# Delta-rule attention and mixture of experts on one core: the chunk's output as v - (1 - g beta) w

### Which function is being tuned?

```python
k = k / maximum(norm(k), 1e-12);  beta = sigmoid(x @ W_beta.T)
v = (x @ W_write.T) * beta;       k_beta = k * beta
A = inverse(I + tril(k_beta k^T * L, -1))
def step(S, (k_i, v_i, kcd_i)):        # v_i = A v, kcd_i = A (k_beta * decay)
    attn = tril(k_i k_i^T * L)
    v_new = v_i - kcd_i @ S
    o_i = (k_i * de) @ S + attn @ v_new
    S = chunk_total_decay * S + (k_i * dw)^T @ v_new
out = out + o @ W_read.T
```

### Which lines change?

Since keys read and write alike, the read state plus attention times new values equals v - (1 - g beta) w, where w is the solved value ahead of the scaling by beta and g is the squared length of the scaled key (1, or less for a row near zero). VectorE makes the factor `kept` = 1 - g beta (`keep_share`) and multiplies w by it into `o`, beside the new values; GpSimd subtracts that from `v` (`make_o`). The output matmuls, ScalarE's copy `take_ks` and VectorE's add `take_o` go; `values_left` reads the state from the PSUM bank.

```diff
+            def make_o(tile):                                  # GpSimd
+                n, s = no(tile), tile[1]
+                pool.wait_ge(u_d, n + 1)
+                pool.tensor_tensor(o[:, s % 2, :], v[:, s, :], o[:, s % 2, :], ALU.subtract).then_inc(o_d, 1)
...
                 for tile in prep:
                     keys(tile)
+                for tile in scan:
+                    make_o(tile)
                 for tile in place:
                     scatter(tile)
...
-            def take_ks(tile):                                 # ScalarE
...
-                act.activation(o[:, b, :], stage[b][:, :], ACT.Copy).then_inc(KS_d, 1)
...
             def key_norms(tile):                               # VectorE
+                dve.tensor_scalar(own[:, s, :], ss[:, s, :], 1e24, 1.0, ALU.mult, ALU.min).then_inc(own_d, 1)
                 dve.tensor_scalar(ss[:, s, :], ss[:, s, :], 1e-24, None, ALU.max).then_inc(ssm_d, 1)
...
+            def keep_share(tile):
...
+                dve.tensor_tensor(own[:, s, :], own[:, s, :], beta[:, s, :], ALU.mult).then_inc(ownb_d, 1)
+                dve.wait_ge(ownb_d, n + 1)
+                dve.tensor_scalar(kept[:, s, :], own[:, s, :], -1.0, 1.0, ALU.mult, ALU.add).then_inc(kept_d, 1)
...
             def values_left(tile):
-                dve.wait_ge(KS_d, n + 1)
+                dve.wait_ge(KS_p, n + 1)
...
-                dve.tensor_tensor(vleft[:, s % 2, :], v[:, s, :], o[:, s % 2, :], ALU.subtract).then_inc(vleft_d, 1)
-            def take_o(tile):
...
-                dve.tensor_tensor(o[:, b, :], o[:, b, :], stage[b][:, :], ALU.add).then_inc(o_d, 1)
+                dve.tensor_tensor(vleft[:, s % 2, :], v[:, s, :], stage[s % 2][:, :], ALU.subtract).then_inc(vleft_d, 1)
...
             def new_values(tile):
                 dve.tensor_tensor(heads(vnew[:, s % 2, :]), heads(stage2[s % 2][:, :]), per_head(beta[:, s, :]), ALU.mult).then_inc(vnew_d, 1)
+                dve.wait_ge(kept_d, n + 1)
+                need(dve, OT_p, n - 1)
+                dve.tensor_tensor(heads(o[:, s % 2, :]), heads(stage2[s % 2][:, :]), per_head(kept[:, s, :]), ALU.mult).then_inc(u_d, 1)
...
-                each(scan[a], take_o, new_state)
+                each(scan[a], new_state)
...
                 each(prep, attention)
+                each(prep, keep_share)
...
-            def outputs(tile):                                 # TensorE
...
-                    last = nc.tensor.matmul(stage[s % 2][:, col(i)], attnT[:, s, col(i)], vnew[:, s % 2, col(i)], start=True, stop=True)
...
-                each(scan[a], outputs, state_update)
+                each(scan[a], state_update)
                 h(1, 0)
-                each(scan[b], outputs, state_update)
+                each(scan[b], state_update)
```

More of the change, by code:

```diff
@@ L190, in attention_and_routing @@
         beta = sb("beta", [P, 4, H])
+        own = sb("own", [P, 4, H])
+        kept = sb("kept", [P, 4, H])
         attnT = sb("attnT", [P, 4, D])
@@ L250, in attention_and_routing @@
         (st_d, mv_d, veps_d, rstd_d, h_d, ss_d, ssm_d, rn_d, k_d, kdw_d, xh_d, hT_p, hThi_d, hT_d, kT_p, kT_d, kdeT_d,
-         v_p, v_d, eb_p, ebh_d, ebs_d, eb_d, eb1_d, beta_d, G_p, attnT_d, U_d, Um_d, KS_p, KS_d, vleft_d, V_p, vnew_d, O_p, o_d, OT_p, oThi_d, oT_d, S_p, S_d,
+         v_p, v_d, eb_p, ebh_d, ebs_d, eb_d, eb1_d, beta_d, own_d, ownb_d, kept_d, G_p, attnT_d, U_d, Um_d, KS_p, vleft_d, V_p, vnew_d, u_d, o_d, OT_p, oThi_d, oT_d, S_p, S_d,
          OP_p, x2_d, st2_d, mv2_d, veps2_d, rstd2_d, h2n_d, HT_p, h2T_d, L_p, lmax_d, nmax_d, ex_d, rsum_d, score_d,
@@ L256, in attention_and_routing @@
                 "st_d mv_d veps_d rstd_d h_d ss_d ssm_d rn_d k_d kdw_d xh_d hT_p hThi_d hT_d kT_p kT_d kdeT_d "
-                "v_p v_d eb_p ebh_d ebs_d eb_d eb1_d beta_d G_p attnT_d U_d Um_d KS_p KS_d vleft_d V_p vnew_d O_p o_d OT_p oThi_d oT_d S_p S_d "
+                "v_p v_d eb_p ebh_d ebs_d eb_d eb1_d beta_d own_d ownb_d kept_d G_p attnT_d U_d Um_d KS_p vleft_d V_p vnew_d u_d o_d OT_p oThi_d oT_d S_p S_d "
                 "OP_p x2_d st2_d mv2_d veps2_d rstd2_d h2n_d HT_p h2T_d L_p lmax_d nmax_d ex_d rsum_d score_d "
@@ L493, in take_v @@
                 act.wait_ge(v_p, n + 1)
-                need(act, vleft_d, n - 3)
+                need(act, o_d, n - 3)
                 act.activation(v[:, s, :], first[s % 2][:, :], ACT.Copy).then_inc(v_d, 1)
@@ L510, in take_ZT @@
                 act.activation(ZT[:, s % 2, :], inv[s % 2][:, :], ACT.Copy).then_inc(ZT_d[l], 1)
-            def take_ks(tile):
-                n, b = no(tile), tile[1] % 2
-                act.wait_ge(KS_p, n + 1)
-                need(act, OT_p, n - 1)
-                act.activation(o[:, b, :], stage[b][:, :], ACT.Copy).then_inc(KS_d, 1)
             def take_oT(tile):
@@ L544, in slot @@
                 a, b = slice(0, 1), slice(1, 2)
-                each(scan[a], take_ks)
                 each(inverse, take_ZT1)
-                each(scan[b], take_ks)
                 each(prep[a], squares)
@@ L633, in sigmoid @@
                 dve.wait_ge(eb_d, n + 1)
-                need(dve, vnew_d, n - 3)
+                need(dve, u_d, n - 3)
                 dve.tensor_scalar(eb[:, s, :], eb[:, s, :], 1.0, None, ALU.add).then_inc(eb1_d, 1)
@@ L637, in sigmoid @@
                 dve.reciprocal(beta[:, s, :], eb[:, s, :]).then_inc(beta_d, 1)
+            def keep_share(tile):
+                n, s = no(tile), tile[1]
+                dve.wait_ge(beta_d, n + 1)
+                dve.wait_ge(own_d, n + 1)
+                dve.tensor_tensor(own[:, s, :], own[:, s, :], beta[:, s, :], ALU.mult).then_inc(ownb_d, 1)
+                dve.wait_ge(ownb_d, n + 1)
+                dve.tensor_scalar(kept[:, s, :], own[:, s, :], -1.0, 1.0, ALU.mult, ALU.add).then_inc(kept_d, 1)
             def attention(tile):
@@ L641, in attention @@
                 dve.wait_ge(G_p, n + 1)
-                need(dve, O_p, n - 3)
+                need(dve, U_d, n - 3)
                 dve.tensor_tensor(heads(attnT[:, s, :]), heads(first[s % 2][:, :]), decay_t[:, :, :], ALU.mult).then_inc(attnT_d, 1)
@@ L665, in values_left @@
                 n, s = no(tile), tile[1]
-                dve.wait_ge(KS_d, n + 1)
+                dve.wait_ge(KS_p, n + 1)
                 dve.wait_ge(v_d, n + 1)
                 need(dve, V_p, n - 1)
-                dve.tensor_tensor(vleft[:, s % 2, :], v[:, s, :], o[:, s % 2, :], ALU.subtract).then_inc(vleft_d, 1)
-            def take_o(tile):
-                n, b = no(tile), tile[1] % 2
-                dve.wait_ge(O_p, n + 1)
-                dve.tensor_tensor(o[:, b, :], o[:, b, :], stage[b][:, :], ALU.add).then_inc(o_d, 1)
+                dve.tensor_tensor(vleft[:, s % 2, :], v[:, s, :], stage[s % 2][:, :], ALU.subtract).then_inc(vleft_d, 1)
             def new_values(tile):
@@ L823, in slot @@
                 horners(1, 0)
-                each(scan[a], take_o, new_state)
+                each(scan[a], new_state)
                 horners(1, 1)
-                each(scan[b], take_o, new_state)
+                each(scan[b], new_state)
                 each(scan[a], low_oT)
@@ L972, in corrected_values @@
                 last.then_inc(V_p, 1)
-            def outputs(tile):
-                n, s = no(tile), tile[1]
-                pe.wait_ge(vnew_d, n + 1)
-                for i in range(H):
-                    last = nc.tensor.matmul(stage[s % 2][:, col(i)], attnT[:, s, col(i)], vnew[:, s % 2, col(i)], start=True, stop=True)
-                last.then_inc(O_p, 1)
             def transpose_o(tile):
@@ L989, in state_update @@
                 n, s = no(tile), tile[1]
+                pe.wait_ge(vnew_d, n + 1)
+                pe.wait_ge(u_d, n + 1)
+                pe.wait_ge(kdw_d, n + 1)
                 for i in range(H):
```

### Where does the old version spend its time?

One profiled execution on the slowest core, in us unless ns is written; L12 is line 12 of the kernel. 1 busy time (PEld: TensorE's weight loads), 2 busy tenths in 40 slices (PEclk: granted clock), 3 DMA queues, 4 the chain that ended last, 5 costly groups with the idle time before them and its releaser, 6 DMA issues.

```text
span 5824.6 us, 137298 instructions
## 1 busy us (share of the span) xinstructions
PE 5600.2 (96%) x34948; PEld 5200.9 (89%) x34949; DVE 2554.7 (44%) x5543; ACT 1839.7 (32%) x3614; POOL 3173.7 (54%) x2320
## 2 busy tenths in 40 slices
PE   8999999999996799999999999999999999999998
PEld 7888888888885799999999999999999999999998
DVE  6888888888887222222222222222222222222222
ACT  3222222222221333333333333333333333333333
POOL 4566556565655455455555555555555555555554
PEclk9999999999998899999999999999999999999999
DMA  2001010101000454555455555545555555454554
GB/s 79 31 27 33 22 33 22 33 22 33 27 29 23 126 108 106 120 106 121 106 122 109 118 110 116 112 106 119 109 114 114 111 117 108 104 122 105 122 110 101
DMA packets 258543, 503.60 MB, mean 86 GB/s; under 512 B 118434, under 2 KB 118691, under 8 KB 249700
## 3 DMA queue, kind: packets, MB, share of 16 engines
q0 software_dynamic: 138640, 287.15, 26.5%
q1 hardware_dynamic: 119764, 214.95, 11.1%
HBM read 320.47 MB, written 181.48 MB: 86 GB/s over the span
## 4 chain that ended last, share of the span: by engine, by line
PE 67%; issue 0%; DMA 0%; ACT 0%; DVE 0%; ACTq 0%; SPq 0%; POOL 0%; POOLq 0%
PE bank L1501 20%; PE bank L1503 20%; PE bank L1502 20%; PE bank L1495 4%; PE bank L1522 3%; DMA slot_b<-slots 0%; DMA xg<-h_rows,slot_b 0%; ACTq L1434 0%; POOL out L1392 0%; DVE xlo L1309 0%; ACT xhi L1448 0%; ACT y L1464 0%; SPq L1264 0%; ACTq L1433 0%; DVE hlo L1319 0%
## 5 line engine op out<-in xcount | busy, mean ns | idle before, releaser
L1501 PE MATMUL bank<-whi,xhi 128*128 x4352 | 1515.1, 348 | 10.4 <-issue 6.0
L1502 PE MATMUL bank<-wlo,xhi 128*128 x4352 | 1467.2, 337 | 0.0
L1503 PE MATMUL bank<-whi,xlo 128*128 x4352 | 1467.1, 337 | 0.0
L1392 POOL DMA_INDIRECT out<-y,slot_b x544 | 866.0, 1592 | 926.3 <-DMA out<-y,slot_b 632.0
L1385 POOL DMA_INDIRECT xg<-h_rows,slot_b x549 | 546.1, 995 | 859.5 <-DMA slot_b<-slots 446.2
L1314 DVE TENSOR_TENSOR hm<-sg,bank 128x384 f32<-128x384 f32 x544 | 301.4, 554 | 1619.5 <-ACT sg L1453 1619.5
L1319 DVE TENSOR_TENSOR hlo<-bank,hhi 128x384 fp32r<-128x384 f32 x544 | 303.3, 558 | 1295.8 <-ACT hhi L1458 1295.8
L1501 PEld LDWEIGHTS bank<-whi,xhi 128*128 128x128 f32 x4352 | 817.3, 188 | 31.6 <-issue 23.0
L1502 PEld LDWEIGHTS bank<-wlo,xhi 128*128 128x128 f32 x4352 | 818.2, 188 | 0.0
L1503 PEld LDWEIGHTS bank<-whi,xlo 128*128 128x128 f32 x4352 | 816.7, 188 | 0.0
L1299 POOL TENSOR_TENSOR wlo<-raw,whi 128x3072 f32 (+1 forms) x128 | 697.1, 5446 | 55.2 <-ACT whi L1427 39.1
(11 more groups left out here) (203 smaller groups left out, 8239.9 us busy)
## 6 DMA issues: line engine op xcount, KB each, us to landing
raw<-in_w_experts SPq DMA_DIRECT2D x66, 2304.0 KB, 9.7
x<-in_x SPq DMA_DIRECT2D x66, 256.0 KB, 2.7
out<-x SPq DMA_DIRECT2D x64, 256.0 KB, 3.1
h_rows<-h SPq DMA_DIRECT2D x64, 256.0 KB, 3.3
slot_b<-slots SPq DMA_DIRECT2D x549, 1.0 KB, 1.7
xg<-h_rows,slot_b POOLq DMA_INDIRECT x549, 3.8
out<-y,slot_b POOLq DMA_INDIRECT x544, 4.8
slots<-pay,posi POOLq DMA_INDIRECT x512, 2.1
```

The lines of the kernel that those rows point to most:

```text
L1392: pool.indirect_dma_start(out_d, bass.IndirectOffsetOnAxis(ap=slot_b[:, j, 0:1], axis=0), y[:, j % 4, :], None, compute_op=ALU.add).then_i ...
L1501: nc.tensor.matmul(out, hi, w_hi[:, bass.ds(at, width)], start=start, stop=False)
L1502: nc.tensor.matmul(out, hi, w_lo[:, bass.ds(at, width)], start=False, stop=False)
L1503: return nc.tensor.matmul(out, lo, w_hi[:, bass.ds(at, width)], start=False, stop=stop)
```

### How fast was the old version?

| | us |
|---|---|
| time, median of 3 runs | 5828.95 (5827.17 to 5830.74) |
| profiled execution, span | 5824.6 |
| TensorE busy in it | 5600.2 (96%) |
| VectorE busy | 2554.7 (44%) |
| ScalarE busy | 1839.7 (32%) |
| GpSimd busy | 3173.7 (54%) |
| TensorE busy, 900 to 1200 us (attention) | 281.96 of 300 |
| VectorE busy, 900 to 1200 us | 255.82 of 300 |
| GpSimd busy, 900 to 1200 us | 177.58 of 300 |
| granted TensorE clock, 900 to 1200 us | 0.98 |

### What did the forecast say?

TensorE and VectorE were taken to limit each other, TensorE's inverse steps waiting for VectorE's. A later level-1 product, less returns of 0.7 and up to 1 us, netted 1.3 us lost a slot, about 41 us over 32: 5870 us, range 5790 to 5915.

### Did it help?

Change in run time: +2.5%.

The changed kernel takes 5972.69 us (5968.65 to 5980.02, 4 runs) against 5829.59 us before (5827.17 to 5830.74, 4 runs): a ratio of 1.0248, 95% interval 1.0234 to 1.0262, so 143 us slower. Over the 32 slots that scan this is 4.5 us a slot. The forecast was slower, 5870 us with a range up to 5915; the time lies above the range.

The account below looks back on a forecast made before the run.

Parts of the forecast that it names:

- Removed matmuls: Output matmuls on TensorE, 16 a slot: 2.1 us a slot go, 68 us over 32 slots if TensorE alone set the pace.
- The GpSimd subtraction behind the key scaling: On GpSimd, about 1.35 us a tile: holds the slot-row cast and payload operations until about 885.6 instead of 881.4.
- the move itself: Ahead of level 1: mask from 883.2 to about 887.5 us, the matmul needing it from 885.1 to about 888.2.
- The cast of the slot rows: On VectorE, behind GpSimd's key scaling: expected to be held until about 885.6 instead of 881.4 us.
- small VectorE operations: Listed on VectorE among what comes, with no size given.
- the place that it priced: Ahead of the level-1 mask: 2.7 us more of GpSimd behind the key scaling, and VectorE 1.5 us later.
- Holds that would dissolve elsewhere: Scatters move later, so the 2.43 us hold of an 8-column VectorE cast partly dissolves, returning up to 1 us.
- less 0.7: On VectorE behind the level-1 mask: removing the add returns about 0.7 us a slot.
- The rival: Small VectorE operations slip between GpSimd's, the later cast's hold goes: 1 us a slot stays, 5797 us; faster overall 0.31.

### Why was the prediction right in direction and wrong in size?

The forecast was 41 us slower; it came out 143 us slower. The main cause: the change puts small VectorE operations beside GpSimd's operations in two places, the factor (`keep_share`, 3.07 us a slot) beside GpSimd's multiplications of the attention matrices, and the payload (`pay`, the weights to be scattered, 1.173 us each instead of 0.226) beside the new subtraction. VectorE is held there until GpSimd's operation ends, TensorE waits for it, and its granted clock falls after the wait. With both places cleared, the factor formed one slot later and the subtraction on VectorE, the kernel took 5794.0 us: the whole 143 us were gone, and 39 us more by the kernel before timed beside it (5833.1 us).

- Removed matmuls worth at most 2.1 us a slot of TensorE: nothing exceeded it. With the two holds away the kernel is 39 us faster, 1.2 us a slot, but a third hold, on the cast of the expert indices (`tidf`), was gone there too (1.094 to 0.186 us each), so this isn't a measure of the matmuls alone.
- The GpSimd subtraction behind the key scaling would hold the payload operations: right. They went from 0.226 to 1.173 us each. The forecast moved VectorE's mask for level 1 of the inverse (`zuT`) by 4.3 us and the product behind it by 3.1. Measured from the first scaling of the new values, the mask starts 8.6 us later now (887.39 to 896.01) and started 5.4 us later before (877.81 to 883.22): a move of 3.2 us, 1.3 of them the second multiplications and 1.9 the held payload. The product moved by 2.1 us (885.10 before, 896.75 now). So the move itself was forecast too large, not too small. The cast of the slot rows was not held (0.20 us in both). Moving the subtraction to VectorE alone gave back 83 us, some of which may be the cast of `tidf`, unheld there too (0.828 to 0.187 us).
- **The failed step: the "small VectorE operations" got no term in the sum.** The forecast named them and added nothing, for no reason that it gave. Those of the factor stand directly behind the attention matrices, where GpSimd starts its own operations on the same matrices at once. They took 3.07 us a slot in place of some 0.8 (168 and 236 ns each when formed elsewhere), and they stand ahead of a product for which TensorE already waited 1.5 us. Added alone to the kernel before, they cost 97 us; formed one slot later in the changed kernel, they gave back 80. In that run, of the two places only the one that the forecast priced was left, and the kernel took 5893.0 us, 60 us more than the kernel before timed beside it and inside the forecast's range: so the forecast direction had a cause in the place that it priced, and most of the missing size lay in what got no term.
- **The second missed term: the granted clock.** The forecast had no term for it; the clock of before was 0.98. Behind 4.89 us of idling it ran 16 matmuls in 3.66 us instead of 2.05, and the stage's clock fell to 0.94. With unread matmuls placed in the two waits, the clock rose to 0.99 and the kernel took 5894.4 us, 78 us less, although the factor and the payload were held as before (970 and 1178 ns). The cast of `tidf` was not held in that run (172 ns against 828), so the clock's part of the 78 us is not known exactly. These 78 us and the 80 and 83 overlap, since shorter waits also keep the clock; they are not to be added.
- Holds that would dissolve elsewhere, up to 1 us a slot: right in sign. The cast of `tidf` went from 1.094 to 0.828 us, 0.5 us a slot. Two others that the forecast did not name shrank more: the first inverse step's addition (`Z`) from 1.320 to 0.766 us and the scaling of the first layer norm (`h`) from 0.891 to 0.544, 1.8 us a slot together. As these rows read, VectorE's hold in part moved, from a place where TensorE waited 1.3 us a slot to one where it waits 4.4.
- The sum: by the forecast's own terms, a product 3.1 us later less 0.7 and less 1, a slot loses 1.4 us, not 1.3; that is 3 us of the time and decides nothing.
- The rival, small operations slipping between GpSimd's, at 5797 us: they do slip, one at a time (0.17 us for one step of the factor that began in a gap), but those that came during an operation waited for its end.

What stays open is the exact split between the waits and the clock, since each run that changed one changed some of the other, and what the cast of `tidf` adds, since it was unheld in three of the runs and no run changed it alone.

### What carries over to other kernels?

A VectorE operation of four columns can cost about as much as the GpSimd operation that runs beside it (here 0.965 us on average, against 0.168 away from it); before adding one, read from the timeline what GpSimd does at that very time, above all where both engines are released by the same event. On a chain that TensorE waits for, form such values where GpSimd only issues transfers, as the run with the factor one slot later did. And where a change makes TensorE idle for several microseconds, count the matmuls behind the wait at the lower clock too, as the rows of the stretch show it.

### What did the runs show of the hardware that was not expected?

Eighteen matmul instructions a slot that nobody reads, placed where TensorE idled, made the kernel 1.3% faster (5972.7 to 5894.4 us); the stage's granted clock rose from 0.94 to 0.99, and how much of the gain is the clock is not separated. And a VectorE operation with two SBUF inputs of 128x4 was held just like a cast or a scalar operation: 965 ns beside GpSimd's multiplications, 168 ns away from them.
